# Five regroupings at the edges of a kernel's stages: outputs in groups, second keys on ScalarE's queue, a table on ScalarE, resonator's numbers made earlier, GpSimd's order in an FFN

## The chip, the cores and the metric

One core of a Trainium2 chip runs the whole program. The metric is the device time of one execution in microseconds (us); the kernel before has a median of 2350.88 us over three runs (2349.79 to 2351.22).

## The reference, cut to what matters

Four layers, each a token mixer and a feed-forward part, with a norm before each, over 2 sequences of 1024 tokens with 128 features. Every mixer has an FFN or a mixture on both sides. In the order of the program, with the stage names of the kernel:

- ffn0a, mix0 (gated scan attention), ffn0b: ternary weights made from `L0_ffn_W1/W2` and `L2_ffn_w_up/w_down` at the start (stage `begin`).
- moe_a, mix1, moe_b: a mixture of 8 experts, routed to the best expert, around two causal attentions of 16 heads with 8 features. The second one has its own keys (`W_k2`).
- ffn2a, mix2, ffn2b: FFN with RMS norm inside, around attention with distance biases (ALiBi: `-|i - j|` times a slope of each head).
- ffn3a, mix3, ffn3b: a soft mixture of 16 experts with 64 slots each, around the resonator.

The resonator needs three numbers for each feature: with gamma = exp(-exp(lmlg)) and re = gamma cos(theta) these are re, re x last_conv_init, and (2 re^2 - gamma^2) x last_conv_init. The output is the 2 x 1024 x 128 array X after the last soft mixture.

## The kernel before, in words

Tokens lie in 16 tiles of 128 (`X`, `xn`), and the normalised tokens also turned (`xnT`). Four tiles are a group (`TPC` = 4, `NCH` = 4 groups). The program is a sequence of stages (`Stage`, line 52); at the end of one that owns semaphores they are cleared and all engines meet (line 54 is where such waits show up). Within a stage each engine has its own list of instructions, written out in the order in which it runs them, and semaphores order the engines among each other. There is no planner except in `causal_attention`, whose order of work is a sorted list (`ORDER`). All DMAs but the indirect ones are issued by SP, in the order written.

**begin (line 295).** SP fetches the ternary weights (lines 325, 327), then X and small columns. GpSimd writes `steps[i, j]` by an iota (line 348). VectorE turns this into `C.dist`, the distance table, with a cast, a negation and a maximum (lines 375 to 379), and then reduces the weights (line 382), from which the cuts, the signs and TensorE's turns (line 414) follow. ScalarE only copies the turned weights (line 404). The table is used in mix2, far later.

**ffn_rms (line 547; run as ffn2a and ffn2b).** A loop over 16 tiles: an up product, GELU (ScalarE), sum of squares (ScalarE, line 628), turns, a down product. GpSimd has one list (line 645): for each group g the scale of that group (lines 654 to 657, after ScalarE has squared its four tiles), and then the norm factors of group g - 1 (`norm.factors`, lines 253 to 258), which need VectorE's sums (`count_group`, lines 229 and 236). VectorE copies the turned tile (line 672), adds group g - 1 to X with its scale (line 679, at tile 4g + 2), sums it up (at 4g + 3), and applies the factors of group g - 2 (line 271, at 4g + 1). The last group is added, summed and applied after the loop.

**moe_ffn (line 1019; run as moe_a and moe_b).** ScalarE copies the rows to be sent (line 1186). VectorE finds each token's place (`slot_index`, line 1243) and each tile's expert (`owner_index`, line 1247); GpSimd then scatters the rows by 16 indirect DMAs (line 1099), SP fetches them back (line 1082), and TensorE turns them (line 1114). In the meantime TensorE, ScalarE and VectorE each read 23 owners into registers. In moe_a only (`raw is not None`), the expert weights are also turned and copied there (lines 1190, 1252).

**mix1.** `project_and_split` (line 1347) makes the queries, keys and second keys, each split into three bf16 parts by ScalarE and VectorE, into two SBUF tensors: `inner` for the keys, `outer` for the queries and, once these are sent, the second keys. SP sends each by six DMAs to DRAM (line 1389), and `fetch_quad` (line 1311) brings a group of four heads back into one of three sets, by 12 DMAs (lines 1319, 1322). SP's list is: queries; keys; quad 0; second keys; quad 1; waits. In `causal_attention` SP then fetches quad 2 and goes on by steps: `send` (row maxima, line 1549), and the next quad when a set comes free. The second keys are read from quad 8 on.

**mix3, resonant_mixer (line 2249).** ScalarE makes gamma and the cosine (lines 2270 to 2273); VectorE reduces the angle (lines 2286 to 2295), joins the numbers (2298 to 2305), all on one column, and then makes the products of 512 columns (lines 2308 to 2317). What follows (turns, addition, norm) is again VectorE's list.

**ffn3b and the end.** The last `softmax_apply` (line 2472) adds tile i to X on VectorE (line 2659). After three stages have closed, the stage `store_x` (line 2851) sends X by two DMAs (line 2859), one for each sequence.

Of the kernel before, what the change touches and what calls it, by code (L numbers as in the profile page):

```python
# [17 lines left out]
BF16 = mybir.dt.bfloat16  # L18
# [4 lines left out]
P = 128  # L23
# [273 lines left out]
def begin(nc, C, I, E, blank, weights, pairs, X):  # L297
# [5 lines left out]
    with Stage(nc, "begin") as S:  # L303
# [7 lines left out]
        back = S.sb("back", [P, DIST0 + SEQ])  # L311
# [7 lines left out]
        with nc.Block() as block:  # L319
# [227 lines left out]
def ffn_rms(nc, C, name, X, xn, xnT, up, down, fetch=None, make_aside=None, again=None, columns=None):  # L547
# [4 lines left out]
    with Stage(nc, name) as S:  # L552
# [15 lines left out]
        with nc.Block() as block:  # L568
# [78 lines left out]
            def _(pool):  # L647
                chain = Chain(pool, own_pool)
                for g in range(G):
                    if g == 1 and aside is not None:  # L650
                        aside.gpsimd(pool)
                    at = slice(g * TPC, (g + 1) * TPC)
                    wait(pool, squared, (g + 1) * TPC)
# [4 lines left out]
                    if g:  # L658
                        norm.factors(pool, g - 1)
# [358 lines left out]

def moe_ffn(nc, C, E, name, X, xn, xnT, raw=None, again=None):
# [10 lines left out]
    with Stage(nc, name) as S:  # L1030
# [29 lines left out]
        p_out = S.ps("p_out", [P, 2, CH])  # L1060
        norm, added = NextNorm(C, S, X, xn, xnT, [p_weights[:, k, :] for k in range(2)], again), S.sem("added")
# [13 lines left out]
        with nc.Block() as block:  # L1075
# [102 lines left out]
            def _(act):  # L1178
# [36 lines left out]
            def _(dve):  # L1215
# [32 lines left out]
                dve.wait_ge(owned, 1)  # L1248
                if raw is not None:
# [40 lines left out]
NP = 3  # L1290
# [36 lines left out]
def stacked_attention_mixer(nc, C, I, X, xn, xnT):  # L1327


    with Stage(nc, "mix1") as M:  # L1330
# [6 lines left out]
        sets = QuadSets(M, parts)  # L1337
        out_bias = M.sb("out_bias", [P, D])
# [3 lines left out]
        project_and_split(nc, C, I, xn, xnT, parts, V, both, sets, out_bias, shifted, masks, halves, ident16)  # L1342
        causal_attention(nc, C, X, sets, out_bias, V, Y, shifted, masks, halves, ident16)
# [3 lines left out]
def project_and_split(nc, C, I, xn, xnT, parts, V, both, sets, out_bias, shifted, masks, halves, ident16):  # L1347
# [4 lines left out]
    with Stage(nc, "mix1_proj") as S:  # L1352
# [5 lines left out]
        outer = S.sb("outer", [P, NP * TOK], BF16)  # L1358
# [9 lines left out]
        sent, masked, ones_set = [S.sem(f"sent{n}") for n in range(3)], S.sem("masked"), S.sem("ones_set")  # L1368
        N = 3 * NCH
        with nc.Block() as block:  # L1370

            @block.sync
            def _(sp):
# [11 lines left out]
                for n, name in enumerate(("q", "k", "k2")):  # L1385
# [26 lines left out]
            def _(act):  # L1412
                act.wait_ge(biased, 1)
                for i in range(N):
# [5 lines left out]
                    if i == 2 * NCH:  # L1420
# [4 lines left out]
                                   bias=bias_s[:, n:n + 1], scale=scale).then_inc(stored, 1)  # L1425

# [73 lines left out]
def causal_attention(nc, C, X, sets, out_bias, V, Y, shifted, masks, halves, ident16):  # L1500
# [19 lines left out]
    with Stage(nc, "mix1_a") as S:  # L1520
# [19 lines left out]
        with nc.Block() as block:  # L1540

            @block.sync
            def _(sp):
# [701 lines left out]
TWO_PI = (6.28125, 0.0019350051879882812, 3.0199159819567e-07)  # L2245
ROUND = 1.5 * 2.0 ** 23


# [642 lines left out]
```

## Time and profile before

| what | value |
|---|---|
| median of three runs | 2350.88 us |
| profiled execution | 2354.28 us |
| its span, first to last instruction | 2352.5 us |
| TensorE, VectorE, ScalarE, GpSimd busy | 86%, 68%, 55%, 21% of the span |
| mean granted TensorE clock | 0.925 of full speed |
| DMA queue of SP and ScalarE | 71374 packets, 47.65 MB |

The span is that of the profiled execution, and all times below count from its start. In a timeline a row has its start, its length, the engine (SPq: SP's queue of DMA issues), the line, the operation, the tensors, and how many like it follow each other; in brackets stands how long the engine was idle before it and what released it. Rows by stretches give the length, each engine's busy time with its count of instructions (PE, weight loads, DVE = VectorE, ACT = ScalarE, POOL = GpSimd), the granted clock (1.00 is 2.4 GHz, 0.50 is 1.2 GHz), the share of the DMA engines' time, and GB/s.

### The profile page before, as it was taken

How to read it: one execution, taken by the hardware profiler on the slowest of the kernel's cores; microseconds unless marked ns; L12 is line 12 of the kernel's file. 1: busy time of each engine (PE TensorE's matmuls, PEld its weight loads, DVE VectorE, ACT ScalarE, POOL GpSimd, SP SyncE). 2: the span in 40 equal slices, each digit the busy share in tenths (PEclk: the TensorE clock that was granted, in tenths of full speed). 3: DMA queues.
4: the chain of work that ended last, by engine and by line, in shares of the span. 5: the costliest groups of instructions: out<-in, count | busy, mean ns of one | idle time of the engine just before them, and what ended most of it. 6: DMA issues, size and time to landing. Idle time of an engine off the chain costs nothing. (4 is left out here: it accounts for less than half of the span.)

```text
span 2352.5 us, 38646 instructions
## 1 busy us (share of the span) xinstructions
PE 2014.3 (86%) x13837; PEld 1330.2 (57%) x13837; DVE 1589.2 (68%) x3146; ACT 1303.3 (55%) x2477; POOL 493.5 (21%) x555
## 2 busy tenths in 40 slices
PE   4766564899999983779999999999999988997998
PEld 3554561333333322756666666666666657886888
DVE  7796355888888822556777777777777766457545
ACT  4205242477777761456666666666666655443443
POOL 2001344111221113432222222222222202001000
PEclk9998685799999975879999999999999998998999
DMA  8000114011111001100000000000000004000000
GB/s 177 1 1 1 46 44 142 16 29 29 29 29 34 24 2 45 45 19 2 6 5 6 6 6 8 5 6 5 5 6 8 3 7 121 1 1 1 1 1 19
DMA packets 74057, 55.25 MB, mean 23 GB/s; under 512 B 24559, under 2 KB 65583, under 8 KB 73743
## 3 DMA queue, kind: packets, MB, share of 16 engines
q1 hardware_dynamic: 71374, 47.65, 7.7%
q0 software_dynamic: 2496, 5.13, 0.6%
q8 instruction: 114, 1.87, 0.3%
q14 instruction: 73, 0.60, 0.1%
HBM read 37.51 MB, written 13.93 MB: 22 GB/s over the span
## 5 line engine op out<-in xcount | busy, mean ns | idle before, releaser
L2176 DVE CUSTOM_DVE_ANT_0 mix_h_weights<-mix_h_p_s,mix_h_bias 128x1024 f32<-128x1024 f32 x256 | 313.3, 1224 | 222.7 <-PE mix_h_p_s L2008 172.6
L1682 ACT ACTIVATE mix_a_e<-mix_a_p_e 128x512 f32<-128x512 f32 (+3 forms) x768 | 328.4, 498 | 129.2 <-PE mix_a_p_e L1634 123.7
L2123 ACT ACTIVATE mix_h_weights<-mix_h_weights,mix_h_neg_max 128x1024 f32<-128x1024 f32 x256 | 294.7, 1151 | 94.4 <-DVE mix_h_neg_max L2176 94.2
L2008 PE MATMUL mix_h_p_s<-mix_h_k,mix_h_q 128*128 128x512 f32 x1024 | 333.1, 447 | 2.9 <-POOL mix_h_k L1952 2.9
L1710 DVE TENSOR_REDUCE mix_a_part_max<-mix_a_p_s 128x2 f32<-128x1024 f32 (+1 forms) x256 | 282.7, 1153 | 24.2 <-PE mix_a_p_s L1610 15.7
L2008 PEld LDWEIGHTS mix_h_p_s<-mix_h_k,mix_h_q 128*128 128x128 f32 x1024 | 180.9, 190 | 152.9 <-issue 128.9
L2019 PE MATMUL mix_h_p_t<-ident,mix_h_weights 128*128 128x128 f32 x2048 | 265.5, 272 | 0.3 <-DVE mix_h_turned L2185 0.3
L2019 PEld LDWEIGHTS mix_h_p_t<-ident,mix_h_weights 128*128 128x128 f32 x2048 | 239.3, 141 | 35.9 <-issue 0.8
L2036 PE MATMUL mix_h_p_y<-mix_h_turned,mix_h_V 128*64 128x512 f32 x1024 | 247.7, 605 | 0.0
L2115 ACT COPY mix_h_turned<-mix_h_p_t 128x512 f32<-128x512 f32 x256 | 150.0, 586 | 168.3 <-PE mix_h_p_t L2019 166.6
L1634 PE MATMUL mix_a_p_e<-mix_qs,mix_ks 50*128 50x512 bf16 (+3 forms) x768 | 187.6, 336 | 15.1 <-ACT mix_a_e L1682 10.8
L1944 POOL TENSOR_SCALAR mix_h_bias<-dist 128x1920 f32<-128x1920 f32 x32 | 161.6, 5050 | 108.3 <-DVE mix_h_neg_max L2176 103.8
L1610 PE MATMUL mix_a_p_s<-mix_ks,mix_qs 48*128 48x512 bf16 (+3 forms) x768 | 145.1, 346 | 42.5 <-PEq L54 20.7
L2185 DVE COPY mix_h_turned<-mix_h_p_t 128x512 f32<-128x512 f32 x256 | 175.7, 686 | 2.0 <-PE mix_h_p_t L2019 2.0
L1648 PE MATMUL mix_a_p_y<-mix_a_e,mix_V 128*9 128x512 f32 (+3 forms) x1536 | 164.8, 502 | 4.6 <-ACT mix_a_y L1688 1.6
L1567 POOL TENSOR_SCALAR_AFFINE_SELECT mix_a_e<-mix_a_e 128x512 f32<-128x512 f32 x128 | 81.6, 637 | 372.6 <-ACT mix_a_e L1682 372.6
L1952 POOL CAST mix_h_k<-mix_h_k 64x512 fp32r<-64x512 f32 x64 | 39.1, 611 | 528.4 <-ACT mix_h_k L2101 528.2
L1634 PEld LDWEIGHTS mix_a_p_e<-mix_qs,mix_ks 50*128 50x128 bf16 x768 | 54.5, 94 | 142.7 <-ACT mix_a_e L1682 133.0
L2036 PEld LDWEIGHTS mix_h_p_y<-mix_h_turned,mix_h_V 128*64 128x64 f32 x1024 | 62.2, 136 | 94.8 <-issue 94.7
L1610 PEld LDWEIGHTS mix_a_p_s<-mix_ks,mix_qs 48*128 48x128 bf16 x768 | 42.3, 95 | 123.5 <-DVE mix_a_part_max L1710 58.9
L1707 DVE TENSOR_REDUCE mix_a_part_max<-mix_a_p_s 128x4 f32<-128x512 f32 (+1 forms) x64 | 61.0, 959 | 28.5 <-PE mix_a_p_s L1616 28.0
L1616 PE MATMUL mix_a_p_s<-mix_masks,mix_halves 64*128 64x128 bf16 x1024 | 79.4, 226 | 0.0
(584 smaller groups left out, 3596.6 us busy)
## 6 DMA issues: line engine op xcount, KB each, us to landing
ffn_raw<-in_L_ffn_W_dram SPq DMA_DIRECT2D x8, 512.0 KB, 6.5
mix_qs<-mix_q SPq DMA_DIRECT2D x32, 96.0 KB
mix_ks<-mix_k SPq DMA_DIRECT2D x32, 96.0 KB
mix_qs<-mix_q SPq DMA_DIRECT2D x32, 64.0 KB
mix_ks<-mix_k SPq DMA_DIRECT2D x32, 64.0 KB
ffn_wo<-in_L_attn_Wo_dram SPq DMA_DIRECT2D x64, 32.0 KB, 2.0
ffn_wg<-in_L_ffn_Wg_dram SPq DMA_DIRECT2D x4, 512.0 KB, 9.0
ffn_wu<-in_L_ffn_Wu_dram SPq DMA_DIRECT2D x4, 512.0 KB, 8.5
```

Of the source, the lines that this page charges most:

```text
L1610: mm = pe.matmul(slot[:, i, at:at + w], q[rows, n, j, g * P:(g + 1) * P], k_[rows, n, j, c * CH:c * CH + w], start=True, stop=False, skip_ ...
L1634: pe.matmul(p_e[at % 3][:, 0:w], k_[rows, n, j // 2, kt * P:(kt + 1) * P], q[rows, n, j // 2, q0:q0 + w], start=True, stop=True).then_inc( ...
L1648: mm = pe.matmul(p_y[32 * j:32 * j + VW, q0 - qc * CH:q0 - qc * CH + w], V[m // QUADS][:, unit + j, kt, :], e[:, (m * NG + n) % 3, j, 0:w] ...
L1682: act.activation(e[:, (m * NG + n) % 3, j % 2 * 2 + j // 2, 0:w], p_e[at % 3][:, 0:w], ACT.Exp).then_inc(e_done, 1)
L1710: ins = dve.tensor_reduce(part_max[:, :, pair, at], slot[:, :, 0:w], AX, ALU.max, negate=True)
L1944: pool.tensor_scalar(bias[u % 2][:, :], dist[:, :], float(np.float32(2.0 ** (-8.0 / (AH - u % AH)))), None, ALU.mult).then_inc(bias_ready, 1)
L2008: mm = pe.matmul(slot[:, keys], q1[u % 2][:, queries], k[u % 2][:, keys], start=(part == 0), stop=stop, skip_group_check=True)
L2019: mm = pe.transpose(p_t[j // TPC][:, j % TPC * P:(j % TPC + 1) * P], weights[g % 3][:, j * P:(j + 1) * P], C.ident[:, :])
L2036: mm = pe.matmul(p_y[half * AD:(half + 1) * AD, :], V[u // HC % 2][:, u % HC, j, :], turned[c][:, j, :], start=(pair == 0), stop=(pair == ...
L2123: act.activation(weights[g % 3][:, :], weights[g % 3][:, :], ACT.Exp, bias=neg_max[:, g % 4:g % 4 + 1], scale=-1.0, accum_out=sums[u % 2][ ...
L2176: dve.tensor_tensor_reduce(weights[g % 3][:, :], p_s[t % 2][:, :], bias[u % 2][:, at:at + SEQ], 1.0, 3.0e38, ALU.add, ALU.min, neg_max[:, ...
L2185: dve.tensor_copy(turned[t // TPC][:, TPC:TPB, at:at + P], p_t[1][:, :].rearrange("p (t a) -> p t a", a=P)).then_inc(t_second, 1)
```

## The change

The three tensors of one column `C.res` outlive the stage in which they are made. `outer` and the semaphore `k2_sent` move from the projection's stage to that of the whole mixer, so that ScalarE's six DMAs may still run when the projection closes. The last point of the diff, GpSimd's order in `ffn_rms`, is not in the title that came with the change.

```diff
 begin
             @block.vector
-                dve.wait_ge(stepped, 1)
-                dve.tensor_copy(C.dist[:, :], steps[:, :]).then_inc(signed, 1)
-                dve.wait_ge(signed, 1)
-                dve.tensor_scalar(back[:, :], C.dist[:, :], -1.0, None, ALU.mult).then_inc(signed, 1)
-                dve.wait_ge(signed, 2)
-                dve.tensor_tensor(C.dist[:, :], C.dist[:, :], back[:, :], ALU.max)
                 dve.wait_ge(w_loaded, 16 * NW)
             @block.scalar
+                act.wait_ge(stepped, 1)
+                act.copy(signed_steps[:, :], steps[:, :]).then_inc(signed, 1)
+                act.wait_ge(signed, 1)
+                act.activation(C.dist[:, :], signed_steps[:, :], ACT.Abs)
 ffn_rms, GpSimd
                     at = slice(g * TPC, (g + 1) * TPC)
+                    if g:
+                        norm.factors(pool, g - 1)
                     wait(pool, squared, (g + 1) * TPC)
...
                     pool.tensor_tensor(scale[:, at], root[:, at], C.neg_one[:, 0:TPC], ALU.pow).then_inc(scale_ready, 1)
-                    if g:
-                        norm.factors(pool, g - 1)
                 norm.factors(pool, G - 1)
 moe_ffn
+        numbers = ResonatorNumbers(C, S) if raw is None else None
             @block.scalar
                     act.copy(sent_rows[:, t, 0:D], xn[:, t, :]).then_inc(copied, 1)
+                if numbers is not None:
+                    numbers.scalar(act)
...
                 act.wait_ge(owned, 1)
             @block.vector
                 dve.tensor_scalar(owner_index[:, 0:NSL], owner[:, :], -1.0, None, ALU.add).then_inc(owned, 1)
                 dve.wait_ge(owned, 1)
+                if numbers is not None:
+                    numbers.reduce_angle(dve)
+                    numbers.join(dve)
 project_and_split, SP
-                for n, name in enumerate(("q", "k", "k2")):
+                for n, name in enumerate(("q", "k")):
                     sp.wait_ge(split, NCH * (n + 1))
...
-                    if name == "k":
-                        sp.wait_ge(ones_set, 2)
-                        for k in range(2):
-                            sp.wait_ge(sent[k], 16 * NP * BATCH)
-                        fetch_quad(sp, sets, 0)
-                fetch_quad(sp, sets, 1)
-                sp.wait_ge(sent[2], 16 * NP * BATCH)
+                sp.wait_ge(ones_set, 2)
+                for n in range(2):
+                    sp.wait_ge(sent[n], 16 * NP * BATCH)
+                fetch_quad(sp, sets, 0)
                 sp.wait_ge(shifted_ok, 64)
 project_and_split, ScalarE, behind its products
+                act.wait_ge(split, 3 * NCH)
+                for a in range(NP):
+                    for b in range(BATCH):
+                        act.dma_start(parts["k2"][a, :, b * H:(b + 1) * H, :].rearrange("d h s -> h d s"),
+                                      split_part(a, 2, slice(b * SEQ, (b + 1) * SEQ))).then_inc(k2_sent, 16)
 causal_attention, SP
-                fetch_quad(sp, sets, 2)
+                for m in range(1, SETS):
+                    fetch_quad(sp, sets, m)
                 send(0)
...
                         wait(sp, e_scores, (m + 1) * NE)
+                        if m + SETS == QUADS:
+                            wait(sp, k2_sent, 16 * NP * BATCH)
                         fetch_quad(sp, sets, m + SETS)
 resonant_mixer: ScalarE's three activations and VectorE's sixteen operations on one column go
 softmax_apply, when out is given (the last one)
+                @block.sync
+                def _(sp):
+                    for g in range(NCH):
+                        b, t = g * TPC // TPB, g * TPC % TPB
+                        wait(sp, w_read, (g + 1) * TPC)
+                        sp.dma_start(out[b].rearrange("(t p) d -> p t d", p=P)[:, t:t + TPC, :],
+                                     X[:, g * TPC:(g + 1) * TPC, :]).then_inc(left, 16)
+                    sp.wait_ge(left, 16 * NCH)
 build_program
-        store_outputs(nc, X, out)
```

The new class `ResonatorNumbers` holds the same operations as the resonator had: `scalar` the two exponentials and, after a wait for the reduced angle, the sine; `reduce_angle` ten operations of VectorE, each waiting for the one before; `join` six, behind a wait for ScalarE's results, which end in `C.res`.

## Rows read from the trace of the kernel before

**Rows 1.** Busy time by stretches, two stretches of the span.
```profile
352.00:402.00 50.00, 18.14 (x24) 5.35 (x24) 23.38 (x38) 14.98 (x24) 17.33 (x27) 0.60 0.49 148
...
2156.00:2179.00 23.00, 8.40 (x32) 6.01 (x32) 18.07 (x74) 5.14 (x9) 4.81 (x8) 0.50 0.00 0
```

**Rows 2.** SP's timeline of DMA issues, around the first attention.
```profile
384.58 0.79 SPq L1319 DMA_DIRECT2D mix_qs<-mix_q  x1
...
390.82 4.02 SPq L1389 DMA_DIRECT2D mix_k<-mix_proj_outer  x6
...
400.83 0.29 SPq L1322 DMA_DIRECT2D mix_ks<-mix_k  x1
...
426.87 31.38 SPq L1549 DMA_DIRECT2D mix_qs<-mix_a_max_rows  x8
```

**Rows 3.** Timeline of the same place, VectorE and TensorE.
```profile
384.22 0.69 DVE L1443 TENSOR_TENSOR mix_proj_outer<-mix_proj_rest,mix_proj_outer 128x512 bf16<-128x512 f32 x1
...
402.17 0.29 PE L1610 MATMUL mix_a_p_s<-mix_ks,mix_qs 48*128 48x128 bf16 x2 [20.71 <-PEq L54]
```

**Rows 4.** VectorE's timeline at the opening of the resonator.
```profile
2156.45 0.15 DVE L2286 TENSOR_SCALAR mix_turns<-columns 128x1 f32<-128x1 f32 x1 [2.25 <-PEq L54]
...
2159.83 1.42 DVE L2308 SCALAR_TENSOR_TENSOR mix_yT<-xnT,mix_past 128x512 f32<-128x512 f32 x2
```

**Rows 5.** Timeline of the first stage, VectorE and SP.
```profile
3.63 3.83 DVE L375 CAST dist<-begin_steps 128x1920 f32<-128x1920 int32 x1 [3.63 <-POOL begin_steps L348]
...
10.77 2.46 DVE L382 TENSOR_REDUCE begin_rows<-begin_raw 128x1 f32<-128x512 f32 x4
...
2.31 0.51 SPq L327 DMA_DIRECT2D begin_raw<-in_L_ffn_w_down_dram  x1
```

**Rows 6.** Timeline of ffn2a, TensorE and VectorE, and one row of ffn2b.
```profile
1031.74 1.16 PE L596 MATMUL ffn2a_p_out<-ffn_down,ffn2a_turned 128*128 128x128 f32 x8 [1.43 <-DVE ffn2a_turned L672]
...
1038.82 1.12 DVE L271 TENSOR_SCALAR xn<-X,ffn2a_n_moments,ffn2a_n_factor 128x128 f32<-128x128 f32 x4 [2.06 <-POOL ffn2a_n_factor L258]
...
1042.98 0.38 DVE L236 BATCH_NORM_AGGREGATE ffn2a_n_moments<-ffn2a_n_stats 128x2 f32<-128x6 f32 x4
...
1045.25 1.13 DVE L679 SCALAR_TENSOR_TENSOR X<-ffn2a_p_out,ffn2a_scale,X 128x128 f32<-128x128 f32 x4 [1.32 <-PE ffn2a_p_out L596]
...
1961.92 1.16 PE L596 MATMUL ffn2b_p_out<-ffn_down,ffn2b_turned 128*128 128x128 f32 x8 [0.77 <-DVE ffn2b_turned L672]
```

**Rows 7.** Timeline of the end, VectorE and SP.
```profile
2344.76 0.35 DVE L2659 SCALAR_TENSOR_TENSOR X<-ffn3b_out_p_w,ffn3b_out_recip,X 128x128 f32<-128x128 f32 x1 [1.44 <-PE ffn3b_out_p_w L2549]
2346.68 1.01 SPq L2859 DMA_DIRECT2D out_dram<-X  x2
```

**Rows 8.** Busy time by stretches, quad 0 moving, then the second keys.
```profile
386.00:392.00 6.00, 0.00 (x0) 0.00 (x0) 0.00 (x0) 0.00 (x0) 0.00 (x0) 0.50 0.40 107
392.00:397.00 5.00, 0.00 (x0) 0.00 (x0) 0.00 (x0) 0.00 (x0) 0.00 (x0) 0.50 1.00 312
```

**Rows 9.** Timeline of the second mixture, VectorE and ScalarE.
```profile
938.65 0.69 DVE L1259 TENSOR_TENSOR moe_b_whole<-moe_b_p_up,moe_b 128x512 f32<-128x512 f32 x1 [28.82 <-PE moe_b_p_up L1122]
...
935.43 0.59 ACT L1182 COPY moe_b_xT<-moe_b_p_x 128x512 f32<-128x512 f32 x1 [11.55 <-PE moe_b_p_x L1114]
```

**Rows 10.** Timeline of the first mixture, VectorE and GpSimd.
```profile
260.97 0.69 DVE L1252 COPY moe_W2T<-moe_a_p_weights 128x512 f32<-128x512 f32 x1 [0.37 <-PE moe_a_p_weights L1133]
...
261.24 0.96 POOL L1099 DMA_INDIRECT moe_a_rows<-moe_a_sent_rows,moe_a_slot_index  x1 [0.30 <-issue]
```

**Rows 11.** DMA issues by line: transfer, count, size, median us to landing.
```profile
begin_raw<-in_L_ffn_w_down_dram SPq DMA_DIRECT2D x1, 256.0 KB, 5.0
```

**Rows 12.** Busy time by stretches, the tail of ffn2a.
```profile
1041.10:1045.25 4.15, 3.84 (x30) 3.17 (x29) 2.80 (x12) 0.78 (x1) 3.67 (x6) 1.00 0.01 4
```

**Rows 13.** Busy time by stretches, the outputs' store.
```profile
2347.60:2351.40 3.80, 0.00 (x0) 0.00 (x0) 0.00 (x0) 0.00 (x0) 0.00 (x0) 0.75 0.95 276
```

**Rows 14.** SP's timeline, its longest issue, during ffn0a.
```profile
48.90 5.23 SPq L1014 DMA_DIRECT2D moe_b<-in_L_ffn_b_dram  x1
```

More of the change, by code:

```diff
@@ L1016, in fetch_experts, with __init__, scalar, reduce_angle @@
     sp.dma_start(E.br[:, :], I["L1_ffn_br"].partition_broadcast(P)).then_inc(E.fetched, 16)
+TWO_PI = (6.28125, 0.0019350051879882812, 3.0199159819567e-07)
+ROUND = 1.5 * 2.0 ** 23
+class ResonatorNumbers:
+    def __init__(self, C, S):
+        self.C = C
+        self.gamma, self.turns, self.angle = (S.sb(f"r_{n}", [P, 1]) for n in ("gamma", "turns", "angle"))
+        self.cosine = S.sb("r_cosine", [P, 1])
+        self.own, self.own_act, self.decayed, self.reduced, self.cos_done = (
+            S.sem(f"r_{n}") for n in ("own", "own_act", "decayed", "reduced", "cos_done"))
+    def scalar(self, act):
+        chain, gamma = Chain(act, self.own_act), self.gamma
+        chain.step(act.activation(gamma[:, :], self.C.res_columns[:, 0:1], ACT.Exp))
+        act.activation(gamma[:, :], gamma[:, :], ACT.Exp, scale=-1.0).then_inc(self.decayed, 1)
+        act.wait_ge(self.reduced, 1)
+        act.activation(self.cosine[:, :], self.angle[:, :], ACT.Sin).then_inc(self.cos_done, 1)
+    def reduce_angle(self, dve):
+        chain, turns, angle, theta = Chain(dve, self.own), self.turns, self.angle, self.C.res_columns[:, 1:2]
+        chain.step(dve.tensor_scalar(turns[:, :], theta, float(1.0 / (2 * np.pi)), None, ALU.mult))
+        chain.step(dve.tensor_scalar(turns[:, :], turns[:, :], ROUND, None, ALU.add))
+        chain.step(dve.tensor_scalar(turns[:, :], turns[:, :], -ROUND, None, ALU.add))
+        chain.step(dve.tensor_copy(angle[:, :], theta))
+        for part in TWO_PI:
+            chain.step(dve.scalar_tensor_tensor(out=angle[:, :], in0=turns[:, :], scalar=-part, in1=angle[:, :],
+                                                op0=ALU.mult, op1=ALU.add))
+        chain.step(dve.tensor_scalar(turns[:, :], angle[:, :], -1.0, None, ALU.mult))
+        chain.step(dve.tensor_tensor(angle[:, :], angle[:, :], turns[:, :], ALU.max))
+        dve.tensor_scalar(angle[:, :], angle[:, :], -1.0, float(np.pi / 2), ALU.mult, ALU.add).then_inc(self.reduced, 1)
+        self.steps = chain.n
+    def join(self, dve):
+        chain, gamma, last = Chain(dve, self.own, self.steps), self.gamma, self.C.res_columns[:, 2:3]
+        re_c, past0, past1 = (self.C.res[:, n:n + 1] for n in range(3))
+        dve.wait_ge(self.decayed, 1)
+        dve.wait_ge(self.cos_done, 1)
+        chain.step(dve.tensor_tensor(re_c, self.cosine[:, :], gamma[:, :], ALU.mult))
+        dve.tensor_tensor(past0, re_c, last, ALU.mult)
+        chain.step(dve.tensor_tensor(past1, re_c, re_c, ALU.mult))
+        chain.step(dve.tensor_tensor(gamma[:, :], gamma[:, :], gamma[:, :], ALU.mult))
+        chain.step(dve.scalar_tensor_tensor(out=past1, in0=past1, scalar=2.0, in1=gamma[:, :], op0=ALU.mult, op1=ALU.subtract))
+        chain.step(dve.tensor_tensor(past1, past1, last, ALU.mult))
@@ L1367, in project_and_split @@
         own, rest_ready = S.sem("own"), S.sem("rest_ready")
[L1368 removed]
+        sent, masked, ones_set = [S.sem(f"sent{n}") for n in range(2)], S.sem("masked"), S.sem("ones_set")
         N = 3 * NCH
@@ L2468, in soft_moe_ffn, with softmax_apply @@
         slot_experts(nc, C, E, name + "_exp", slotsT, eout)
-        softmax_apply(nc, C, name + "_out", False, X, xn, xnT, x_parts, se_parts, slotsT, eout, again=not last)
-def softmax_apply(nc, C, name, into, X, xn, xnT, x_parts, se_parts, slotsT, eout, again=False):
+        softmax_apply(nc, C, name + "_out", False, X, xn, xnT, x_parts, se_parts, slotsT, eout, again=out is None, out=out)
+def softmax_apply(nc, C, name, into, X, xn, xnT, x_parts, se_parts, slotsT, eout, again=False, out=None):
     TILES = BATCH * TPB
@@ L2506, in softmax_apply @@
         norm = NextNorm(C, S, X, xn, xnT, [p_w[USE["N", g] % 2][:, :] for g in range(NCH)]) if again else None
+        left = S.sem("left")
         with nc.Block() as block:
+            if out is not None:
+                @block.sync
[6 more added lines that the diff above has]
+                    sp.wait_ge(left, 16 * NCH)
             @block.tensor
```

63 lines of the change are left out of this document (11 added, 52 removed).

## The prediction, made before the changed kernel ran

> **What bounds the kernel now.** I read the busy times by stage first. Over long stretches TensorE is the limit, but two stretches are nearly empty: from 352 to 402 us TensorE works 18.14 of 50 us, and from 2156 to 2179 us VectorE works 18.07 of 23 us with TensorE idle for most of them [rows 1]. So the place to look is where one engine runs alone at a stage's edge, and I went on to the timeline of each edge that the diff touches. What is to be seen there: the projection stage of causal attention is held open by SP's queue [rows 2, 3]; the resonator opens with tiny VectorE operations before its first wide one [rows 4]; the first stage begins with VectorE on a table that nobody needs yet [rows 5]; in the squared-norm FFN VectorE sits waiting for GpSimd in mid-loop [rows 6]; and the end is a lone store [rows 7]. TensorE's granted clock is low in both empty stretches, 0.60 and 0.50 [rows 1]; since TensorE waits for others there, I count nothing for it. The sum is made against the profiled execution (2354.28 us, span 2352.5); the median of the three timed runs is 3.40 us less, and I take the same difference off it. About 0.2% (4.7 us) is what a measurement of this kernel can tell from no change.
>
> **The second keys (project_and_split).** Now SP fetches quad 0 (from 384.58), sends the second keys (390.82, six issues in 4.02 us), fetches quad 1 (last issue 400.83 + 0.29 = 401.12), and only then does the stage close: TensorE starts the attention at 402.17 after 20.71 us of waiting [rows 2, 3]. Closing thus takes 402.17 - 401.12 = 1.05 us. In the changed kernel SP's list ends with quad 0, at 390.8. ScalarE's six issues start when VectorE has made the last part (384.22 + 0.69 = 384.91 [rows 3]) and, at 4.02 us in all, end at 388.9, before SP. The stage can close at 390.8 + 1.05 = 391.87. But TensorE then needs quad 0 landed, which was hidden before. Its transfers kept the DMA engines 0.40 busy for 6 us (2.4 us of full work) and the keys 1.00 busy for 5 us [rows 8]; together 7.4 us of full work from 386 on end at 393.4. I take 393.5 as TensorE's start: **-8.7 us**. The bounds: 391.87 (-10.3) if quad 0 lands in time, and 396.0 (-6.2) if the keys' 4.02 us of issuing delay SP's as they did on one queue; I stand nearer the first because what is left between them is transfer work, which the rows show below full use while quad 0 is issued. Quads 1 and 2, 24 issues of some 6.2 us a dozen, now stand ahead of the first send of row maxima on SP. They would end about 404.5, and that send goes out at 426.87, some 9 us earlier in the new timeline [rows 2]: 13 us of slack, cost nothing. The wait added ahead of quad 8 is for keys that landed long before.
>
> **The resonator's numbers.** They begin at 2156.45 and VectorE's first wide operation starts at 2159.83 [rows 4]; all that follows in this stage waits for VectorE, so their removal gives **-3.4 us**. The same sixteen operations run in the second mixture, on VectorE behind the owner indices. There VectorE next works at 938.65, after 28.82 us of idleness, and ScalarE, which gets three activations and the table load, idles 11.55 us before it first copies x [rows 9]. The chain is 3.4 us on VectorE, and ScalarE's register loads begin some 2.3 us later: covered. With that cover gone it would cost its full 3.4 us, which is the other bound (0). What could go wrong is the scatter, which GpSimd issues just then and on which TensorE's first work there depends. In the first mixture VectorE's copies of 0.69 us lie beside such issues and each issue keeps 0.96 us [rows 10], so I take 0. The Trainium skill ("SBUF — State Buffer", section "Who interferes with whom") says that VectorE in a two-port mode locks GpSimd out of writing DMA descriptors; those copies read PSUM, so that row does not test it. By the rule alone the numbers' operations, which read SBUF, could hold up the scatter, and the sum would be that of case (b) below.
>
> **The distance table.** VectorE's cast starts at 3.63 and the first weight reduction at 10.77, for which the weights are long there: the last is issued from 2.31 to 2.82 and lands 5.0 us later, at 7.8 [rows 5, 11]. Reductions from 7.8 on: **-2.9 us**, as VectorE carries the whole chain to the end of the stage. ScalarE's two passes of 1920 columns, at 0.59 us for 512 [rows 9], take 4.4 us from about 3.7 and are over by 8.2, long before its first copy. The bounds: -3.5 (landing counted from the issue's start) and -1.5 (weights late by another 1.4 us, as x's loads share the engines).
>
> **GpSimd's order in ffn_rms (twice).** Now the scale of group g stands ahead of the norm factors of group g-1; the diff turns them round. VectorE's wait of 2.06 us for such factors and an earlier one of the same kind, which TensorE felt as 1.43 us, go away [rows 6]. But the last scale now stands behind factors that need VectorE's sums of the third group, now ready at 1042.98 + 0.38. With the second stall gone these come 2.06 earlier, 1041.3; GpSimd then needs 3.67 us of work and its gaps, about 4.0, for factors and scale, and the last addition, which waits for that scale, starts at 1045.3 against 1045.25 now [rows 6, 12]. So the second gain is lost again and the first stays: -1.4. In the second such stage TensorE felt the first wait as 0.77 us [rows 6]; by the same count -0.6. Together **-2.0 us**. The bounds: -6.3 if both waits come out whole in both stages (2.06 + 1.43 + 2.06 + 0.77), +4.0 if neither comes out and the tail is pushed by 2 us in each.
>
> **The outputs.** VectorE's last addition ends at 2345.11; SP issues at 2346.68, the 1.57 us between being three stages that close; 1 MB moves from 2347.6 to 2351.4, and the span ends 1.1 us after [rows 7, 13]. Afterwards SP issues the last quarter at 2345.2, data start some 0.9 us later as now, run 3.8 / 4 = 0.95 us, and then the three closings and the 1.1 us follow, less the closing of the store's own stage (1.57 / 3, about 0.5): 2345.2 + 0.9 + 0.95 + 1.57 + 1.1 - 0.5 = 2349.2, or 3.3 us earlier. The earlier three quarters leave beside work. As a quarter need not land in proportion, I take **-2.9 us** (bounds -3.4, and -1.5 if it lands no faster than half of the whole).
>
> **The sum.** -8.7 - 3.4 - 2.9 - 2.0 - 2.9 = -19.9: the profiled time would be 2334.4, the median **2331.0 us**.
>
> **Rivals.** (a) The two queues do not really issue side by side: ScalarE's 4.02 us are added to SP's again, 4.0 us come back, 2335.0. For it: quad 0 alone already keeps the engines at 0.40 only, so issuing, not moving, sets its pace; against it: no row shows two queues at once. The Trainium skill's page "DMA: Bandwidth & Descriptors" ("Queues, rings and completion order") says the two queues have no descriptor generator of their own, which is this case. Chance 0.17. (b) The numbers delay the scatter in the second mixture by their whole length: +3.4, 2334.4. Chance 0.08. (c) The tail of ffn_rms is not late, since GpSimd's chain overlaps the last copies more than I count: -4.1 more, 2326.9. Chance 0.08. (d) Slower: ScalarE's issues are as slow as SP's slowest, 5.23 us [rows 14], when a queue backs up. Then the stage closes at 384.91 + 6 x 5.23 + 1.05 = 417.3, 15.2 us later than now, and less the other 11.2 us the kernel ends 4.0 us above before, 2354.9. It decides the sign from 4.57 us an issue and passes 0.2% at 5.35. Against it: SP's own six take 4.02 us together. Chance 0.07, of which 0.03 beyond 0.2%. That the change does not do what it says is true of ffn_rms alone, where it removes two waits a stage and makes one, and the forecast has that in.
>
> **Numbers.** The forecast has 0.60. The range must take in (a), (b), most of (c) and the forecast's bounds: 2325 to 2338. Faster by over 0.2%: all but (d), 0.93; within: 0.04; slower: 0.03.
>
> **What would show it.** Right: TensorE's first attention product about 9 us after quad 0's first issue, ended by a DMA; VectorE's first operation of the resonator at once wide; the first reduction at 7.8; the last addition of ffn_rms waiting for GpSimd; the last store about 1 us long with three closings behind it. Wrong: SP's quad 0 issues stretched beyond 6.2 us, the scatter's 0.96 us grown, or ScalarE's six issues past SP's end.

## The result, and the profile after

The changed kernel has a median of 2340.11 us (2338.98 to 2345.65, six runs) against 2350.8 us for the kernel before in the same measurement: a ratio of 0.9953, 95% interval 0.9944 to 0.9963, which is 11.1 us less. Forecast were 19.9 us less, 2331.0, with a range up to 2338. The direction is right; the size is little over half, outside the range.

The profiled execution took 2338.98 us with a span of 2337.2, so the two profiled executions lie 15.3 us apart, and the medians less. That matters below: single executions of one program differ in stages which nobody touched.

The rows that answer to those of before, edge by edge. Causal attention's opening, timeline of the changed kernel (SPq and ACTq are the queues of DMA issues of SP and ScalarE):

```profile
383.67 0.79 SPq L1371 DMA_DIRECT2D mix_qs<-mix_q  x1
384.28 4.92 ACTq L1478 DMA_DIRECT2D mix_k<-mix_outer  x6
391.52 0.29 SPq L1374 DMA_DIRECT2D mix_ks<-mix_k  x1
392.79 0.71 SPq L1371 DMA_DIRECT2D mix_qs<-mix_q  x1
398.64 0.29 PE L1667 MATMUL mix_a_p_s<-mix_ks,mix_qs 48*128 48x128 bf16 x2 [18.46 <-DMA mix_ks<-mix_k]
423.30 2.48 SPq L1603 DMA_DIRECT2D mix_qs<-mix_a_max_rows  x4
```

SP's list is over with quad 0 at 391.81 and the next stage is open at 392.79, 1 us later, as in [rows 2, 3]. But TensorE starts at 398.64, and what ends its wait is now a transfer, quad 0 itself. The slack of the queue holds: quads 1 and 2 are issued long before the first send, now at 423.30. The same place by stretches:

```profile
384.00:386.00 2.00, 0.00 (x0) 0.00 (x0) 0.25 (x1) 0.00 (x0) 0.00 (x0) 0.50 0.32 45
386.00:392.00 6.00, 0.00 (x0) 0.00 (x0) 0.00 (x0) 0.00 (x0) 0.00 (x0) 0.50 0.96 298
392.00:398.64 6.64, 0.00 (x1) 0.01 (x2) 0.60 (x2) 1.28 (x1) 5.73 (x2) 0.50 0.39 127
```

The DMA engines are full for 6 us (0.96) where before they were at 0.40 [rows 8], and then they are at 0.39 for the 6.6 us in which TensorE still waits; part of that is quad 1, issued from 392.79 on. Most of the bytes were quick; the last of quad 0's were not.

The other edges in the same timeline, in order: the first stage, the second mixture, ffn2a's tail, the resonator, the end.

```profile
3.63 1.79 ACT L397 CAST begin_signed_steps<-begin_steps 128x1920 f32<-128x1920 int32 x1 [1.56 <-POOL begin_steps L348]
5.45 1.80 ACT L399 ACTIVATE dist<-begin_signed_steps 128x1920 f32<-128x1920 f32 x1
6.95 2.46 DVE L376 TENSOR_REDUCE begin_rows<-begin_raw 128x1 f32<-128x512 f32 x4 [6.95 <-DMA begin_raw<-in_L_ffn_w_down_dram]
...
902.08 1.09 POOL L1146 DMA_INDIRECT moe_b_rows<-moe_b_sent_rows,moe_b_slot_index  x1 [13.52 <-DVE moe_b_slot_index L1292]
902.09 0.15 DVE L1040 TENSOR_SCALAR moe_b_r_turns<-columns 128x1 f32<-128x1 f32 x1
903.47 0.96 POOL L1146 DMA_INDIRECT moe_b_rows<-moe_b_sent_rows,moe_b_slot_index  x1 [0.30 <-issue]
904.73 0.95 POOL L1146 DMA_INDIRECT moe_b_rows<-moe_b_sent_rows,moe_b_slot_index  x1 [0.30 <-issue]
905.15 0.16 DVE L1062 TENSOR_TENSOR res<-res,columns 128x1 f32<-128x1 f32 x1
...
1031.59 0.20 POOL L256 TENSOR_SCALAR ffn2a_n_spread<-ffn2a_n_moments 128x4 f32<-128x4 f32 x1 [3.64 <-DVE ffn2a_n_moments L236]
1034.57 1.01 POOL L657 TENSOR_TENSOR ffn2a_scale<-ffn2a_root,neg_one 128x4 f32<-128x4 f32 x1
1035.61 1.13 DVE L677 SCALAR_TENSOR_TENSOR X<-ffn2a_p_out,ffn2a_scale,X 128x128 f32<-128x128 f32 x4 [3.53 <-POOL ffn2a_scale L657]
...
2148.19 1.41 DVE L2330 SCALAR_TENSOR_TENSOR mix_yT<-xnT,res 128x512 f32<-128x512 f32 x2 [2.35 <-PEq L54]
...
2332.88 0.35 DVE L2692 SCALAR_TENSOR_TENSOR X<-ffn3b_out_p_w,ffn3b_out_recip,X 128x128 f32<-128x128 f32 x1 [1.43 <-PE ffn3b_out_p_w L2582]
2333.26 0.37 SPq L2539 DMA_DIRECT2D out_dram<-X  x1
```

Against [rows 5]: the reductions start at 6.95 and not 10.77, and what they wait for is the last weights. Against [rows 9, 10]: the numbers run from 902.09 to 905.31 beside the first scatters, which keep 0.96 us and gaps of 0.30 (the very first takes 1.09 us, as it did before). Against [rows 6]: no wait for factors in mid-loop, but one of 3.53 us for the last scale. Against [rows 4]: the resonator opens with the wide operation. Against [rows 7]: from the last addition's end (2333.23) to the span's end (2337.2) it is 4.0 us, where it was 7.4.

### The profile page after: what moved, and what is told of

Read it like the earlier page. It is cut to its first block and busy times, and to the rows that moved or that the text cites. A ratio compares the mean times of both kernels' runs of the same rounds, so it can differ in the third digit from the quotient of the medians.

```text
span 2337.2 us, 38622 instructions
## 1 busy us (share of the span) xinstructions
PE 2010.1 (86%) x13837; PEld 1334.5 (57%) x13837; DVE 1582.2 (68%) x3143; ACT 1305.3 (56%) x2478; POOL 490.2 (21%) x555
```

## The experiments

Times are given as the ratio to the kernel before in the same measurement, with its 95% interval; the us behind it are the ratio's distance from 1 times 2351 us.

**The parts one by one.** Four kernels are the kernel before with one part of the change, and nothing else:

```diff
 p_keys: project_and_split, ScalarE; SP's list ends with quad 0
+                        act.dma_start(parts["k2"][a, ...], split_part(a, 2, ...)).then_inc(k2_sent, 16)
 p_table: begin; VectorE's three operations go
+                act.copy(signed_steps[:, :], steps[:, :]).then_inc(signed, 1)
+                act.activation(C.dist[:, :], signed_steps[:, :], ACT.Abs)
 p_res: moe_b; the resonator's own sixteen operations and three activations go
+                    numbers.reduce_angle(dve)
+                    numbers.join(dve)
 p_ends: last softmax_apply; store_outputs goes
+                        sp.dma_start(out[b]..., X[:, g * TPC:(g + 1) * TPC, :]).then_inc(left, 16)
```

> The kernel before with the second keys' part of the change alone (ScalarE sends them, quads 1 and 2 fetched behind the stage). Theory 1 (quad 0's own landing, some 5 us behind its last issue, was left out of the forecast, and the second keys beside it stretch issue and landing): TensorE's first attention product about 14 to 15 us after quad 0's first issue, instead of 17.6 before; time -2.5 to -3.5 us against the kernel before. Theory 2 (the step is worth what was forecast, and the rest of the change took it back): the first product 9 us after quad 0's first issue, time -8.7 us.

Measured: 0.9987 (0.9979 to 0.9996), 3.1 us less. Quad 0's first issue at 384.40, first product at 398.69: 14.29 us. Theory 1, by the profile and by the time; the rest of the change took nothing back.

> The kernel before with the distance table's part alone (ScalarE makes it in two passes). In the changed kernel the first FFN stage starts 3.9 us earlier, but the stage of causal attention only 0.6 us earlier. Theory 1 (stages in between give most of it back, as TensorE's granted clock falls to 0.50 at 20 us and they hold other waits): time -0.5 to -1.5 us against the kernel before. Theory 2 (what was lost behind is chance of that one execution): -2.9 to -3.9 us.

Measured: 0.9988 (0.9979 to 0.9998), 2.8 us less. The interval, 0.5 to 4.9 us, takes in both theories; the profiles speak for theory 2, as theory 1 rested on one execution. TensorE's first product of causal attention's projection shows it. Its row in the timeline of the kernel with the outputs alone:

```profile
357.01 3.78 PE L1408 MATMUL mix_proj_p<-xnT,mix_proj_W 128*128 128x512 f32 x4 [7.20 <-DMA mix_out_bias<-in_L_attn_b_proj_dram]
```

of the kernel with the numbers alone, which up to there runs the same code:

```profile
360.21 6.26 PE L1462 MATMUL mix_proj_p<-xnT,mix_proj_W 128*128 128x512 f32 x8 [7.22 <-DMA mix_out_bias<-in_L_attn_b_proj_dram]
```

of the kernel with the table alone:

```profile
354.83 5.34 PE L1406 MATMUL mix_proj_p<-xnT,mix_proj_W 128*128 128x512 f32 x6 [7.20 <-DMA mix_out_bias<-in_L_attn_b_proj_dram]
```

and of the changed kernel in a second profile:

```profile
354.89 5.02 PE L1457 MATMUL mix_proj_p<-xnT,mix_proj_W 128*128 128x512 f32 x6 [7.20 <-DMA mix_out_bias<-in_L_attn_b_proj_dram]
```

The first two are 3.2 us apart by themselves. Over all profiles this product comes at 358.25 on average in the five kernels without the table's part (before, second keys, numbers, outputs, GpSimd's order), and at 355.68 in the ten with it: 2.6 us earlier. The single profiles spread over 3 us in each group (357.01 to 360.21, and 354.15 to 357.40).

> The kernel before with the resonator's numbers alone moved into the second mixture. Theory 1 (covered there by idle VectorE and ScalarE): -3.4 us in all, with the second mixture as long as before within 0.5 us. Rival (the numbers hold up GpSimd's scatter or the owners): 0, with the second mixture 3.4 us longer.

Measured: 0.9991 (0.9983 to 1.0), 2.1 us less with an interval from 4.0 to 0. By its profile the resonator opens at once with the wide operation (at 2155.63, with 2.48 us of idleness before it), and the second mixture is as long as before: 33.98 us from its first scatter to the first of its results, where it was 34.13. That is theory 1; the time alone, whose interval takes in 3.4 and 0, cannot tell it from the rival.

> The kernel before with the outputs' part alone (four groups leave within the last stage). Theory 1: from VectorE's last addition to the span's end 4.0 us instead of 7.4, time -3.4 us. Rival (what the earlier groups cost beside the last stage's work takes part of it): -1.5 us, with the last additions later.

Measured: 0.9987 (0.9978 to 0.9996), 3.1 us less. The last addition ends at 2343.57 and the span at 2347.6, 4.0 us later: theory 1 by the profile. The time's interval, 0.9 to 5.2 us, takes in the rival's 1.5 too.

The fifth part alone, on the kernel before:

```diff
+                    if g:
+                        norm.factors(pool, g - 1)
                     wait(pool, squared, (g + 1) * TPC)
...
-                    if g:
-                        norm.factors(pool, g - 1)
```

> The kernel before with GpSimd's order in the two ffn_rms stages alone turned round. Theory 1: both waits of VectorE for factors go, and a wait of some 3 to 3.5 us for the last scale comes; ffn2a -1.3, ffn2b -0.4, time -1.5 to -2 us. Rival: nothing that can be measured, 0 within 1 us.

Measured: 0.9997 (0.9988 to 1.0005), 0.7 us less, not to be told from nothing. The waits are as theory 1 has them, 3.5 us in ffn2a and 2.9 in ffn2b for the last scale; from ffn2a's first product to the next stage's first it takes 42.19 us, where it took 44.71. So ffn2a is shorter, as theory 1 has it, and the time agrees with both.

The five add up to 11.8 us; the whole change has 11.1. Within these intervals no interplay of the parts shows: what is missing is missing in the parts, and above all in one of them.

**The second keys later.** The changed kernel, with ScalarE's six issues taken out, and in the attention stage, behind quads 1 and 2:

```diff
+                for a in range(NP):
+                    for b in range(BATCH):
+                        sp.dma_start(sets.parts["k2"][a, ...], outer[:, a * TOK + b * SEQ:...]).then_inc(k2_sent, 16)
                 send(0)
```

> The changed kernel, with the second keys sent by SP in the attention stage, behind the fetch of quads 1 and 2, and not by ScalarE beside quad 0. Theory 1 (the second keys' transfers hold up quad 0's issue and landing, and landing takes some 4.7 us behind the last issue in any case): quad 0's twelve issues back at 6.2 us from 8.1, last landing about 4.7 us behind the last issue, TensorE's first product about 11 us after quad 0's first issue instead of 15; time -3.5 to -4 us against the changed kernel, which is -14 to -15 against the kernel before. Theory 2 (quad 0 takes as long whatever goes beside it): no change from the changed kernel, -10.7 against the kernel before. Theory 3 (the second keys come back as a wait at quad 8 or at the first row maxima): the first product earlier, and the time no better or worse.

Measured: 0.994 (0.9926 to 0.9955), 14.1 us less than before. Timeline of this kernel:

```profile
383.14 0.79 SPq L1371 DMA_DIRECT2D mix_qs<-mix_q  x1
389.05 0.30 SPq L1374 DMA_DIRECT2D mix_ks<-mix_k  x1
394.26 0.29 PE L1666 MATMUL mix_a_p_s<-mix_ks,mix_qs 48*128 48x128 bf16 x2 [14.46 <-DMA mix_ks<-mix_k]
403.25 4.14 SPq L1605 DMA_DIRECT2D mix_k<-mix_outer  x6
```

The twelve issues are back at 6.2 us, the first product comes 11.12 us after the first issue and 4.9 after the end of the last. Theory 1 by the profile. The time is 3 us under the changed kernel's 11.1, and 2 us under its 12.2 in a second measurement (below), which agrees with theory 1 within the intervals.

**A third of the keys beside quad 0.** As the run before, but ScalarE sends two of the six at the end of its list in the projection:

```diff
+                act.wait_ge(split, 3 * NCH)
+                for b in range(BATCH):
+                    act.dma_start(parts["k2"][0, ...], split_part(0, 2, ...)).then_inc(k2_sent, 16)
...
-                for a in range(NP):
+                for a in range(1, NP):
```

> As the second keys sent late, but a third of them (two of six issues, 512 of 1536 KB) by ScalarE beside quad 0. Theory 1 (the amount that moves beside quad 0 sets how much later it lands): first product 12 to 13 us after quad 0's first issue, between 11.1 without and 14.3 to 15.0 with all six beside it. Rival (any second queue in use costs the whole delay): 14 to 15 us. Other rival (only the last issues matter, the first two are over before quad 0 is slowed): 11.1 us.

Measured: first issue 384.52, first product 396.76, so 12.24 us, and 0.9934 (0.9921 to 0.9947). That is where theory 1 has it, but the evidence is one profile: another kernel with no keys beside quad 0 (both amendments, below) comes to 11.78 us, and the four profiles with all six beside it to 14.29, 14.42, 14.54 and 14.97. All six cost 2.5 us or more; that a third costs something is likely and not shown.

**Quad 0's issues shared.** As with the keys late; `fetch_quad` gets the pairs of heads to fetch, SP takes one, ScalarE the other (after the same waits).

```diff
-                fetch_quad(sp, sets, 0)
+                fetch_quad(sp, sets, 0, (0,))
...
+                fetch_quad(act, sets, 0, (1,))
```

> As the run with the second keys behind quads 1 and 2, and quad 0's twelve issues shared: six on SP, six on ScalarE's queue at the same time. Theory 1 (issuing sets quad 0's pace and two queues issue side by side): both lists over in 3.1 us, first product about 8 us after the first issue, another -2.5 to -3 us. Theory 2 (two queues share one maker of descriptors, so twelve issues take 6.2 us in all): first product still 11 us after the first issue, the same time as without sharing.

Measured: 0.9934 (0.9919 to 0.995). The lists are over 4.26 us after the first issue (383.56 to 387.82), between the 3.1 us of two queues that issue side by side and the 6.2 of one, yet the first product comes at 396.02, 12.46 us after it: no sooner than without sharing. Theory 1 misses, theory 2 has the time right and the issuing wrong, and the pace of issuing is not what quad 0 waits for.

**The same bytes in more transfers.** `fetch_quad` brings the queries' copies one by one; in one kernel with two amendments (the second keys late, and the tail of ffn_rms as in the next paragraph), in the other on the changed kernel as it is:

```diff
-            sp.dma_start(Q.q[row:row + width, n, :, :]..., Q.parts["q"][a, ...].unsqueeze(0).to_broadcast([NP - a, HD, 2 * SEQ])
-                         ).then_inc(Q.loaded[n], 16)
+            for r in range(row, row + width, HD):
+                sp.dma_start(Q.q[r:r + HD, n, :, :]..., Q.parts["q"][a, ...]).then_inc(Q.loaded[n], 16)
```

> As the run with both amendments, and each quad's queries brought in by 12 transfers of 8 rows instead of 6 broadcasts of 24, 16 and 8 rows (18 issues a quad instead of 12, the same bytes). Alone, quad 0 lands 11 us after its first issue and 4.9 us after its last, while all DMA engines together are busy to 0.40 and sharing out the issues did not help. Theory 1 (the broadcasts of several copies use few of the DMA engines, so that quad 0 waits for the fullest of them): with the same bytes in 8-row transfers the first attention product comes 8.5 to 9.5 us after quad 0's first issue, though issuing grows to some 7 us, and the time falls by another 1.5 to 2.5 us. By the Trainium skill (DMA: Bandwidth & Descriptors, section Why a DMA increments its semaphore by 16 and not by 1) a transfer runs on the largest number of engines up to 16 that divides the slowest dimension of both sides, the lowest-numbered ones; a broadcast of 3 copies would be on 3 engines and one of 2 copies on 2. Theory 2 (landing takes a fixed 4.9 us behind the last issue): issuing of 7 us and 4.9 us give 12 us, 1 us later than without, and the time is 0 to 1 us longer.

> The changed kernel with nothing but the queries of each quad in 8-row transfers; ScalarE still sends the second keys beside quad 0. Theory 1 (the forecast's count of 7.4 us of full DMA work was right, and failed because quad 0's work lay on few engines): first attention product 9.5 to 11.5 us after quad 0's first issue instead of 14.3 to 15.0, time -3 to -5 us against the changed kernel. Theory 2 (the second keys beside it cost 3 to 4 us in any case): 12 to 13 us after the first issue. Theory 3 (landing takes a fixed time behind the last issue): 15 us or more.

Measured: 0.9901 (0.9887 to 0.9916) and 0.993 (0.9917 to 0.9944), which are 23.3 and 16.5 us less than before. Timeline of the one with both amendments:

```profile
381.34 0.99 SPq L1373 DMA_DIRECT2D mix_qs<-mix_q  x3
387.19 0.29 SPq L1375 DMA_DIRECT2D mix_ks<-mix_k  x1
390.13 0.28 PE L1667 MATMUL mix_a_p_s<-mix_ks,mix_qs 48*128 48x128 bf16 x2 [11.71 <-DMA mix_ks<-mix_k]
```

and of the other, with the second keys beside quad 0:

```profile
383.47 0.99 SPq L1372 DMA_DIRECT2D mix_qs<-mix_q  x3
384.19 4.99 ACTq L1478 DMA_DIRECT2D mix_k<-mix_outer  x6
394.82 0.29 PE L1667 MATMUL mix_a_p_s<-mix_ks,mix_qs 48*128 48x128 bf16 x2 [14.65 <-DMA mix_ks<-mix_k]
```

8.79 us from first issue to first product without the keys beside, 2.7 behind the last issue; 11.35 with them. Theory 1 in both: landing has no fixed length behind the last issue (4.9 and 5.5 us with broadcasts, 2.7 without). With the amendments it comes from 11.78 us to 8.79, on the changed kernel from 14.97 to 11.35. The keys beside quad 0 still cost 2.6 us. Against the kernel with the amendments alone (below) the time fell by 3.8 us, more than the 1.5 to 2.5 expected, but the two intervals overlap.

How many engines are at work behind quad 0's last issue can be read from the DMA engines' share, as one of the 16 is 0.06. With broadcasts and both amendments, that issue ends at 388.54 and quad 1's first starts at 389.51. Quad 1's first bytes can be expected near 391, since quad 0's came 1.5 us behind its first issue. With 8-row transfers the last issue ends at 387.48 and quad 1's first starts at 388.48. Busy time by stretches, first with broadcasts:

```profile
388.54:389.54 1.00, 0.00 (x0) 0.00 (x0) 0.00 (x0) 0.02 (x1) 0.00 (x0) 0.50 0.51 156
390.00:391.00 1.00, 0.00 (x0) 0.00 (x0) 0.31 (x2) 0.81 (x1) 1.00 (x1) 0.50 0.12 45
```

then with 8-row transfers:

```profile
387.48:388.48 1.00, 0.00 (x0) 0.00 (x0) 0.00 (x0) 0.00 (x0) 0.00 (x0) 0.50 0.62 131
388.48:388.98 0.50, 0.00 (x0) 0.00 (x0) 0.31 (x1) 0.49 (x1) 0.46 (x1) 0.50 0.08 16
```

In the microsecond behind the last issue much still moves in both (0.51 and 0.62). With broadcasts, from 390 to 391, when only quad 0's bytes can still be moving, the share is 0.12, two engines of 16. With 8-row transfers ten engines (0.62) are at work in that first microsecond, and then nearly none. So the broadcasts held quad 0 up, by leaving its last bytes to few engines. The Trainium skill ("DMA: Bandwidth & Descriptors", section "Why a DMA increments its semaphore by 16 and not by 1") says that a transfer is spread over the largest number of DMA engines, up to 16, that divides the slowest dimension of both its sides, and over the lowest-numbered ones; by that a broadcast of three copies runs on 3 engines and one of two copies on 2. The share of 0.12 agrees with it. What fills the time from there to the first product (394.08 and 390.13) is not shown.

**The tail of ffn_rms.** The changed kernel, with the factors of the third group behind the last scale again:

```diff
-                    if g:
+                    if 0 < g < G - 1:
                         norm.factors(pool, g - 1)
...
+                norm.factors(pool, G - 2)
                 norm.factors(pool, G - 1)
```

> The changed kernel, with GpSimd's order of before in the last group only: the last scale ahead of the factors of the third group. Theory 1 (VectorE's wait of 3.5 us in ffn2a and 2.9 us in ffn2b for the last scale is the tail of both stages): the last addition some 3 us earlier in each, time -5 to -6 us against the changed kernel. Rival (the factors of the third group are then late by the 2.5 us of the scale): 0 to -1 us.

Measured: 0.9943 (0.9929 to 0.9958), 13.4 us less than before. In ffn2a the wait for the last scale is still 1.76 us:

```profile
1031.69 0.19 ACT L626 ACTIVATION_READ_ACCUMULATOR ffn2a_square<-ffn2a_whole 128x1 f32 x1
1033.68 1.01 POOL L657 TENSOR_TENSOR ffn2a_scale<-ffn2a_root,neg_one 128x4 f32<-128x4 f32 x1
1034.72 1.13 DVE L678 SCALAR_TENSOR_TENSOR X<-ffn2a_p_out,ffn2a_scale,X 128x128 f32<-128x128 f32 x4 [1.76 <-POOL ffn2a_scale L657]
```

That is 1.2 to 2.3 us under the changed kernel's two measurements, within the intervals, and between theory and rival. The wait falls by 1.8 us in ffn2a and 0.6 in ffn2b (2.93 to 2.30), neither by 3 nor by nothing: the last sum of squares is itself only there at 1031.88, and GpSimd's four operations take it to 1034.69. So 1.8 us of the tail's 3.5 are to be had by order; the rest is the sum's late arrival from ScalarE and GpSimd's 2.8 us for the scale.

**Together.** The changed kernel again, and with both amendments (keys late, last scale first):

> The changed kernel itself, once more, beside the next two, so that they are compared with it in the same runs and a third profile shows which stages vary by themselves. If the five parts simply add up: -11 to -12 us against the kernel before. Stages that the change does not touch (scan, gate, the attention from its first product on, the slots of ffn3a) vary by 1 to 5 us between executions in either direction; first attention product 14 to 15 us after quad 0's first issue as in the other profiles with the second keys on ScalarE.

> The changed kernel with both amendments: second keys sent by SP behind quads 1 and 2, and the last scale of ffn_rms ahead of the third group's factors. Theory 1 (both removed waits are on the path that sets the end and add up): first attention product 11.1 us after quad 0's first issue (-3.5 to -3.9), VectorE's wait for the last scale 1.8 us in ffn2a and 2.3 us in ffn2b instead of 3.5 and 2.9 (-2.4): 5 to 6 us under the changed kernel, -16 to -18 against the kernel before. Rival (what is gained at the first product is lost in the attention by its order of work): 2 to 3 us under the changed kernel.

Measured: 0.9948 (0.9932 to 0.9963) and 0.9917 (0.9904 to 0.9929), 12.2 and 19.5 us less than before. The amendments are worth about 7 us together by the ratios and 5.2 by the medians (2338.38 and 2333.17 us). Theory 1's 5 to 6 fit both; the rival's 2 to 3 are at the edge of the intervals, and all five executions with the amendments are faster than all six without. The first product comes 14.54 and 11.78 us after quad 0's first issue. The kernel with 8-row transfers as well (23.3 us less) is the fastest of all.

## Why the prediction was wrong, by its own steps

| term | forecast | shown in profiles | alone, timed (interval) |
|---|---|---|---|
| second keys | -8.7 | -2.6 to -3.3 | -3.1 (-4.9 to -0.9) |
| resonator | -3.4 | -3.4 | -2.1 (-4.0 to 0) |
| distance table | -2.9 | -3.8 at its edge, -2.6 by causal attention | -2.8 (-4.9 to -0.5) |
| ffn_rms | -2.0 | -1.6 and -0.2 | -0.7 (-2.8 to +1.2) |
| outputs | -2.9 | -3.4 | -3.1 (-5.2 to -0.9) |

The column of the profiles takes the second keys by the time from quad 0's first issue to the first product, 17.59 before, 14.97 in the changed kernel and 14.29 with the second keys alone, and ffn_rms as means of the profiles with and without its order (ffn2a, ffn2b). Of the 8.8 us missing between 19.9 and 11.1, the parts' times put 5.6 on the second keys, whose -8.7 lies outside their interval. The 1.3 each of the resonator and ffn_rms lie within theirs.

**The step that failed** is the second keys' "I take 393.5 as TensorE's start". Its first half is right: SP's list ends with quad 0, ScalarE's issues end first, the stage closes 1 us behind SP. The second half took quad 0 as landed when 7.4 us of DMA work are done. Those 7.4 us were done about then: the engines' share falls from 0.96 to 0.39 at 392. But TensorE waits for the last piece of quad 0, and this had two more terms. Without the keys beside it, quad 0 lands 11.1 to 11.8 us after its first issue (second keys late, both amendments), where the forecast's 8.9 us had the keys in too: its last bytes come over two of the 16 engines, so that work counted in full engines says too little. With the keys beside it are 14.3 to 15.0, of which the issues, stretched from 6.2 to 8.1 us, are a part. That is 398.9 to 399.6 in the timeline of before, behind both of the term's bounds (391.87 and 396.0). Against 17.6 before, the closing held that long, the gain is what is left. Quad 0's own landing could not be read at its place, where the closing of the stage ended TensorE's wait; but the forecast had a landing of 5.0 us [rows 11] in its term for the table, and none in this one. With it, 390.8 + 5.0 = 395.8, the term would have been -6.4, and the keys beside it would still have been missing.

**Rival (a)**, at 2335.0, had about the size of the second loss (4.0 us; the keys beside cost 2.5 to 3.9) but put it on issuing alone, and SP's issues grew by 1.9 us, not 4.0. The Trainium skill's "DMA: Bandwidth & Descriptors" ("Queues, rings and completion order"), that the two queues have no descriptor generator of their own, agrees in part: twelve issues on two queues took 4.26 us, more than 3.1 and less than 6.2, and SP's issues beside ScalarE's took 8.1, less than the 10.2 of one after the other. **Rival (b)** did not come: the scatter beside the numbers keeps its 0.96 us and the second mixture its length. The rule of the Trainium skill ("SBUF — State Buffer", "Who interferes with whom"), by which VectorE in a two-port mode locks GpSimd out, does not show in these operations of one column; that any of them runs in such a mode is not shown. **Rival (c)** is excluded by the waits of 3.5 and 2.9 us, **rival (d)** by ScalarE's six issues in 4.92 us.

**The distance table** came out in size (-2.8 for -2.9), in part by luck: the reductions start 3.8 us earlier, past the term's bound of -3.5, as they wait for the landing and this came at 6.95 and not 7.8; then some 1.2 us are gone by causal attention. TensorE's clock is one of the things that vary on the way: from 20 to 32 us it was granted at 1.00 in the kernel before, 0.50 in the changed kernel and 0.70 in its second profile. **The outputs** gave 3.4 us by the profile, which is nearer the 3.3 of the working than the 2.9 that the term took; the time alone cannot tell the two apart. **The resonator** gave its 3.4 us where it was removed, at no cost that the second mixture's rows show; its time alone is 2.1, with an interval that takes in 3.4. **ffn_rms** had its mechanism right to the tenth (factors and scale from 1031.59 to 1035.58, 4.0 us), and its price in the second of the two stages is not to be told from nothing.

**The profiled executions' 15.3 us** are not more gain than was timed. The end of the attention is one of the places that vary. Busy time by stretches in the kernel before, 430 to 460 us behind its first product:

```profile
832.17:842.17 10.00, 8.66 (x68) 2.00 (x64) 3.31 (x7) 7.85 (x20) 2.36 (x4) 1.00 0.01 2
842.17:852.17 10.00, 9.04 (x54) 2.26 (x52) 0.55 (x2) 6.30 (x17) 2.80 (x6) 0.60 0.01 2
852.17:862.17 10.00, 9.47 (x43) 1.85 (x43) 0.55 (x2) 6.83 (x14) 0.03 (x1) 0.54 0.00 0
```

and the same stretches in the kernel with the resonator's numbers alone, which does not touch this stage:

```profile
835.04:845.04 10.00, 8.66 (x68) 1.99 (x64) 3.30 (x7) 7.85 (x20) 2.37 (x4) 1.00 0.01 2
845.04:855.04 10.00, 8.17 (x67) 2.44 (x64) 0.55 (x2) 8.57 (x22) 2.82 (x6) 1.00 0.01 2
855.04:865.04 10.00, 8.86 (x50) 1.98 (x49) 0.55 (x2) 8.21 (x17) 0.00 (x0) 0.83 0.01 2
```

The granted clock is 0.60 and 0.54 in one, so mostly the lower level of 1.2 GHz, and 1.00 and 0.83 in the other, mostly 2.4, after the same ten microseconds of the same work (TensorE busy for 8.66 in both), and from the first product to the output projection's first the attention takes 474.4 us and 470.3. The changed kernel's profile had the second course. In the five kernels that share the attention's code (before, table, numbers, outputs, GpSimd's order) it takes 469.1 to 474.4 us. So a difference of 4.1 us needs no change, and it is about what 15.3 exceeds 11.1 by. What makes the clock take one course or the other is open.

## What to carry to other kernels

When a wait at a stage's edge is removed, the next one is often the landing of what was issued behind it: count from the last issue to the last byte, with what moves beside it, and not bytes over rate. A DMA share of 0.1 with an engine waiting, as behind quad 0 here, says that a transfer has been left to few engines, and splitting it can help where sharing out its issues does not. And a term of 3 us is not to be read from one pair of executions: time each part alone, or average a stage over the profiles that share its code.

## What was not expected of the hardware

- The same 768 KB of a quad land 11.1 to 11.8 us after the first issue with broadcasts, 8.8 us with 8-row transfers, though these are 18 issues and not 12; behind the broadcasts the share fell to 0.12, two engines of 16, for a microsecond.
- A second queue's transfers delay the first's: 11.1 and 11.8 us with none beside, 12.2 with 512 KB, 14.3 to 15.0 with 1536 KB.
- TensorE's granted clock at the end of one and the same attention (440 to 460 us behind its first product) is about 0.57 in the execution before and 0.92 in the one with the numbers alone, with 4.1 us between them in the whole attention.
